# Second attention of a four-layer kernel: fp16 halves of three turned blocks on GpSimd, V and gate bias emptied by ACT

**Profiler page.** One profiled execution on the slowest core, in us unless ns is written; L12 is line 12 of the kernel. 1 busy time (PEld: TensorE's weight loads), 2 busy tenths in 40 slices (PEclk: granted clock), 3 DMA queues, 4 the chain that ended last, 5 costly groups with the idle time before them and its releaser, 6 DMA issues. The chain is left out here.

```text
span 1570.0 us, 37779 instructions
## 1 busy us (share of the span) xinstructions
PE 1412.7 (90%) x12163; PEld 804.4 (51%) x12163; DVE 1129.1 (72%) x2584; ACT 990.6 (63%) x2128; POOL 831.0 (53%) x1009
## 2 busy tenths in 40 slices
PE   5999999999999999999978999888888888887835
PEld 3666666666666666666646776522332332332215
DVE  5657666675766667676587888888888888888833
ACT  2666665666666666666647888747677677675722
POOL 4676777677677767767765445621222231231633
PEclk8999999999999999999989999979999999999968
DMA  6100000000010001001000000131111111111201
GB/s 196 30 22 22 27 23 20 20 27 20 20 27 20 20 22 26 20 20 27 20 18 2 0 0 5 44 83 45 45 34 39 42 34 47 39 32 56 57 8 34
DMA packets 74396, 50.83 MB, mean 32 GB/s; under 512 B 31099, under 2 KB 63728, under 8 KB 74192
## 3 DMA queue, kind: packets, MB, share of 16 engines
q1 hardware_dynamic: 71232, 45.70, 10.7%
q10 hardware_dynamic: 1760, 3.02, 0.6%
q0 software_dynamic: 1344, 1.33, 0.3%
HBM read 38.18 MB, written 13.28 MB: 33 GB/s over the span
## 5 line engine op out<-in xcount | busy, mean ns | idle before, releaser
L620 ACT ACTIVATE prob<-score_ps,nmax 128x512 f32<-128x512 f32 (+3 forms) x512 | 266.8, 528 | 149.6 <-DVE nmax L692 149.6
L692 DVE TENSOR_REDUCE nmax<-score_ps 128x1 f32<-128x512 f32 (+3 forms) x512 | 225.2, 482 | 184.5 <-PE score_ps L498 179.5
L1988 DVE TENSOR_REDUCE a_nm<-a_s 128x1 f16<-128x512 f32 x512 | 323.9, 686 | 41.6 <-PE a_s L1824 38.8
L1946 ACT ACTIVATE a_pt<-a_st 128x1024 f32<-128x1024 f32 x256 | 261.7, 1024 | 123.2 <-PE a_st L1828 122.5
L1824 PE MATMUL a_s<-a_kop,a_qop 64*128 64x512 f16 x512 | 184.9, 402 | 61.0 <-DVE a_nm L1988 54.4
L510 PE MATMUL pt_ps<-ident,prob 128*128 128x128 f32 x1280 | 182.8, 273 | 2.6 <-ACT pt L629 1.4
L629 ACT ACTIVATE pt<-pt_ps 128x512 f32<-128x512 f32 (+1 forms) x192 | 102.9, 536 | 123.7 <-PE pt_ps L510 123.7
L1828 PE MATMUL a_st<-a_qop,a_kop 64*128 64x512 f16 x512 | 174.9, 394 | 0.0
L1860 PE MATMUL a_pv<-a_pt,a_vaug 128*32 128x256 f32 x2048 | 166.0, 396 | 7.6 <-ACT a_pvs L1951 5.7
L817 POOL TENSOR_SCALAR_AFFINE_SELECT k_h<-k 64x512 f16<-64x512 f32 x130 | 80.7, 621 | 171.6 <-ACT k L653 159.1
L510 PEld LDWEIGHTS pt_ps<-ident,prob 128*128 128x128 f32 x1280 | 145.7, 141 | 35.2 <-ACT pt L629 1.6
(11 more groups left out here) (389 smaller groups left out, 3118.6 us busy)
## 6 DMA issues: line engine op xcount, KB each, us to landing
r_bc<-r_parts SPq DMA_DIRECT2D x128, 128.0 KB, 2.8
a_qop<-q_parts SPq DMA_DIRECT2D x64, 64.0 KB, 1.9
a_kop<-k_parts SPq DMA_DIRECT2D x64, 64.0 KB, 1.9
e_w<-in_L_ffn_w_dram SPq DMA_DIRECT2D x16, 256.0 KB, 3.1
x_tok<-in_L_attn_input_dram SPq DMA_DIRECT2D x4, 512.0 KB, 13.3
r_parts<-rsum SPq DMA_DIRECT2D x128, 2.0 KB, 2.1
q_parts<-a_q_h SPq DMA_DIRECT2D x16, 128.0 KB, 2.3
k_parts<-a_k_h SPq DMA_DIRECT2D x16, 128.0 KB, 2.3
```

The lines of the kernel that those rows point to most:

```text
L620: ins = nc.scalar.activation(prob[h][:, P_OFF[c]:P_OFF[c] + w], score_ps[u][:, col:col + w], ACT.Exp, bias=nmax[h][:, c:c + 1], accum_out= ...
L692: ins = nc.vector.tensor_reduce(nmax[h][:, c:c + 1], score_ps[u][:, col:col + P * (c + 1)], AX.X, ALU.max, negate=True)
L1946: nc.scalar.activation(pt[kc % 2][r][:, :, :], st_ps[r][:, :, :], ACT.Exp, scale=1.0 / SC).then_inc(exp_done[r], 1)
L1988: nc.vector.tensor_reduce(nm[g % 2][:, c, hh:hh + 1], s_ps[j][:, :], AX.X, ALU.max, negate=True).then_inc(max_done[j], 1)
```

**Starting point.**

| | before |
|---|---|
| runs, median of 3 (lowest to highest) | 1573.88 us (1572.33 to 1574.44) |
| profiled execution: its time, its span | 1571.84 us, 1570.0 us |
| busy share of the span: PE, DVE, ACT, POOL | 90%, 72%, 63%, 53% |
| of 1230 to 1295 us, inside the middle batches: PE, DVE, ACT, POOL busy | 55.05, 55.26, 45.97, 19.35 of 65 us |
| granted clock there | 1.00 |
| one middle batch, from one a_ct_l (1224.22) to the next (1282.26) | 58.04 us |

**Computes.**

```python
mixed_q, mixed_k, mixed_v = x @ wq + bq, x @ wk + bk, x @ wv + bv
glo = mean(mixed_q, axis=1, keepdims=True)
c = tanh(mixed_q @ wfq + bfq + (glo @ wfg + bfg))          # glo @ wfg: the gate bias
P = sigmoid(sum(c * up)) * S;  Z = sigmoid(sum(c * uz)) * S   # for each head
G = -(j - P) ** 2 * 2.0 / Z ** 2
probs = softmax(q @ k.T / sqrt(D) + G)
x = layernorm(x + (probs @ v) @ wo + bo)
logits = x @ gate_w                                        # the router of the fourth layer
```

**Modification.** ACT copies each of the three turned blocks once in fp32 into xs, and GpSimd makes the high half from it (affine_select, as a conversion) and then the low half. ACT also empties V and the gate bias. The steps Q, ctx3 and CT move to other half slots, and TensorE waits for GpSimd's halves. In the preparation of batch 0 the tokens are split as before. Left out below are the plumbing of returned functions and the semaphore's name.

```diff
@@ -1314,11 +1314,11 @@
 PARTS = 7 * 16
 ZERO_PARTS = 8
 PREP = ["XT", "Q", "K", "GB", "F", "PZ", "CF", "V"]
-MIDDLE = {4: "nm0", 8: "nm1", 9: "CT", 10: "OUT", 12: "nm2", 13: "RX", 15: "RD"}
-END = {0: "ctx1", 1: "XT", 2: "Q", 3: "RC", 4: "ctx2", 5: "K", 6: "GB", 7: "F", 8: "ctx3", 9: "PZ", 11: "CF", 12: "ctx0",
+MIDDLE = {3: "Q", 4: "nm0", 7: "ctx3", 8: "nm1", 10: "OUT", 12: "nm2", 13: "RX", 15: "RD"}
+END = {0: "ctx1", 1: "XT", 3: "RC", 4: "ctx2", 5: "K", 6: "GB", 7: "F", 8: "CT", 9: "PZ", 11: "CF", 12: "ctx0",
        13: "V", 14: "RL", 15: "nm3"}
-FIRST_MIDDLE = {4: "nm0", 8: "nm1", 12: "nm2"}
-FIRST_END = {4: "XT", 5: "Q", 6: "K", 7: "GB", 8: "F", 9: "PZ", 11: "CF", 12: "ctx0", 13: "V", 15: "nm3"}
+FIRST_MIDDLE = {4: "nm0", 6: "Q", 8: "nm1", 12: "nm2"}
+FIRST_END = {4: "XT", 6: "K", 7: "GB", 8: "F", 9: "PZ", 11: "CF", 12: "ctx0", 13: "V", 15: "nm3"}
 SLOTS = 4 * G
 EXPS_AT = {("last", 1): 0, ("tail", 0): 1, ("tail", 15): 2}
 CHOSEN_AT = {("last", 2): 0, ("tail", 1): 1, ("tail", 15): 2}
@@ -1442,15 +1442,19 @@
             def run(kind, b, nb):
                 if name == "F":
                     pe.wait_ge(q_split, nb + 1)
+                elif kind != "prep0":
+                    pe.wait_ge(xt_hi, 2 * nb + 1)
                 shared(kind, b, name)
                 nc.tensor.matmul(misc[:, :], w_h[:, k, :], xh[:, :], start=True, stop=False)
                 nc.tensor.matmul(misc[:, :], w_l[:, k, :], xh[:, :], start=False, stop=False)
                 nc.tensor.matmul(misc[:, :], w_h[:, k, :], xl[:, :], start=False, stop=True).then_inc(misc_mm, 1)
             return run
 
-        def rows(name, k, xh, xl):
+        def rows(name, k, xh, xl, halved=None):
 
             def run(kind, b, nb):
+                if name == "OUT":
+                    pe.wait_ge(halved, 2 * nb + 2)
                 shared(kind, b, name)
                 for c in range(QC):
                     cs = slice(c * P, (c + 1) * P)
@@ -1493,6 +1497,18 @@
                 nc.scalar.activation(dst[:, :], misc[:, :], ACT.Copy).then_inc(signal, 1)
             return run
 
+        def turned(name):
+            def run(kind, b, nb):
+                used(kind, b, name)
+                nc.scalar.activation(xs[:, :, :].rearrange("p c d -> p (c d)"), misc[:, :], ACT.Copy).then_inc(misc_out, 1)
+            return run
+
+        high_of_tokens = high("XT", xt_h, xt_hi)
+        turned_tokens = turned("XT")
+
+        def tokens(kind, b, nb):
+            (high_of_tokens if kind == "prep0" else turned_tokens)(kind, b, nb)
+
         def queries(kind, b, nb):
             act.wait_ge(q_split, nb)
             used(kind, b, "Q")
@@ -1505,6 +1521,15 @@
             used(kind, b, "K")
             nc.scalar.activation(k32[:, :], misc[:, :], ACT.Identity, bias=bk_s[:, :], scale=K_SCALE).then_inc(misc_out, 1)
 
+        def gate_bias(kind, b, nb):
+            used(kind, b, "GB")
+            nc.scalar.activation(gbias[:, :], misc[:, 0:1], ACT.Identity, bias=bf[:, :], scale=1.0 / S).then_inc(misc_out, 1)
+
+        def values(kind, b, nb):
+            act.wait_ge(vaug_done, G * nb)
+            used(kind, b, "V")
+            nc.scalar.activation(v32[:, :], misc[:, :], ACT.Copy).then_inc(misc_out, 1)
+
         def gates(kind, b, nb):
             used(kind, b, "F")
             nc.scalar.activation(c32[:, :], misc[:, :], ACT.Tanh, bias=gbias[:, :]).then_inc(misc_out, 1)
@@ -1520,28 +1545,18 @@
             used(kind, b, "CF")
             nc.scalar.activation(coef_t[:, :], misc16[:, 0:S], ACT.Copy).then_inc(misc_out, 1)
 
-        return used, high, {"XT": high("XT", xt_h, xt_hi), "Q": queries, "K": keys, "F": gates, "PZ": sigmoids,
-                            "CF": coefficients}
+        return used, turned, {"XT": tokens, "Q": queries, "K": keys, "GB": gate_bias, "F": gates, "PZ": sigmoids,
+                            "CF": coefficients, "V": values}
 
     def dve_steps(dve):
         def used(kind, b, name):
             dve.wait_ge(misc_mm, use(kind, b, name) + 1)
 
-        def low(name, hi, lo, signal):
-            def run(kind, b, nb):
-                used(kind, b, name)
-                dve.wait_ge(signal, nb + 1)
-                nc.vector.tensor_tensor(lo[:, :], misc[:, :], hi[:, :], ALU.subtract).then_inc(misc_out, 1)
-            return run
-
-        def values(kind, b, nb):
-            dve.wait_ge(vaug_done, G * nb)
-            used(kind, b, "V")
-            nc.vector.tensor_copy(v32[:, :], misc[:, :]).then_inc(misc_out, 1)
-
-        def gate_bias(kind, b, nb):
-            used(kind, b, "GB")
-            nc.vector.scalar_tensor_tensor(gbias[:, :], misc[:, 0:1], 1.0 / S, bf[:, :], ALU.mult, ALU.add).then_inc(misc_out, 1)
+        def tokens(kind, b, nb):
+            if kind == "prep0":
+                used(kind, b, "XT")
+                dve.wait_ge(xt_hi, 1)
+                nc.vector.tensor_tensor(xt_l[:, :], misc[:, :], xt_h[:, :], ALU.subtract).then_inc(misc_out, 1)
 
         def centres(kind, b, nb):
 
@@ -1564,6 +1579,20 @@
                                         pattern=[[1, S]], channel_multiplier=0).then_inc(pool_steps, 1)
                 pool.wait_ge(pool_steps, 2 * nb + at)
                 nc.gpsimd.tensor_tensor(lo[:, :], src[:, :], hi[:, :], ALU.subtract).then_inc(done, 1)
+            return run
+
+        def halves(name, hi, lo, signal, made, at):
+
+            def run(kind, b, nb):
+                if kind == "prep0":
+                    return
+                pool.wait_ge(misc_out, use(kind, b, name) + 1)
+                pool_gate(nc, m, slice(0, P), at)
+                src = xs[:, :, :].rearrange("p c d -> p (c d)")
+                nc.gpsimd.affine_select(out=hi[:, :], in_=src, compare_op=ALU.is_ge, fill=0.0, base=0,
+                                        pattern=[[1, S]], channel_multiplier=0).then_inc(signal, 1)
+                pool.wait_ge(signal, 2 * nb + made)
+                nc.gpsimd.tensor_tensor(lo[:, :], src, hi[:, :], ALU.subtract).then_inc(signal, 1)
             return run
 
         def values(nb, g):
@@ -1893,6 +1922,7 @@
                 mm.then_inc(misc_mm, 1)
 
             def router(kind, b, cb):
+                pe.wait_ge(r.rx_hi, 2 * cb + 2)
                 shared(kind, b, "RL")
                 for c in range(QC):
                     cs, o = slice(c * P, (c + 1) * P), misc[:, c * E1:(c + 1) * E1]
@@ -1914,7 +1944,7 @@
                 return run
 
             schedule(pe, {"RX": rows_t, "RL": router, "RC": counts("RC"), "RD": counts("RD"), **turns, "scores": scores, "value": value,
-                          "ctx": context, "nm": maxima_t, "CT": context_t, "OUT": rows("OUT", 4, ct_h, ct_l)})
+                          "ctx": context, "nm": maxima_t, "CT": context_t, "OUT": rows("OUT", 4, ct_h, ct_l, ct_hi)})
 
         @block.scalar
         def _(act):
@@ -1924,6 +1954,8 @@
             def slot(kind, b, at):
                 if at == 0 and kind in ("first", "middle"):
 
+                    if kind == "middle":
+                        act.wait_ge(misc_out, use(kind, b, "ctx1"))
                     nc.scalar.activation(xs[:, :, :].rearrange("p c d -> p (c d)"), m_flat(m.x)[:, ds((b + 1) * S, S)],
                                          ACT.Copy).then_inc(xs_in, 1)
 
@@ -1933,7 +1965,18 @@
                     act.wait_ge(r.shifted, h + 1)
                     nc.scalar.activation(r.expo[:, hs, :], r.logit[:, hs, :], ACT.Exp).then_inc(r.exps_done, 1)
 
-            used, high, turns = prep.act(act)
+            used, turned, turns = prep.act(act)
+
+            def copied(name):
+                copy = turned(name)
+
+                def run(kind, b, cb):
+                    if name == "RX" or kind != "middle":
+                        act.wait_ge(ct_hi if name == "RX" else r.rx_hi, 2 * (cb + 1) if name == "RX" else 2 * cb)
+                    else:
+                        act.wait_ge(xt_hi, 2 * (b + 1) + 1)
+                    copy(kind, b, cb)
+                return run
 
             def exponentials(r, head, unit):
                 if not unit:
@@ -1956,8 +1999,8 @@
                 used(kind, b, f"nm{g}")
                 nc.scalar.activation(nm_t[g % 2][:, :], misc16[0:G, 0:S], ACT.Copy).then_inc(misc_out, 1)
 
-            schedule(act, {"RX": high("RX", xr_h, r.rx_hi), "setup": setup, "slot": slot, **turns, "scores": exponentials, "group_end": group_end, "nm": maxima,
-                           "CT": high("CT", ct_h, ct_hi)})
+            schedule(act, {"RX": copied("RX"), "setup": setup, "slot": slot, **turns, "scores": exponentials, "group_end": group_end, "nm": maxima,
+                           "CT": copied("CT")})
 
         @block.vector
         def _(dve):
@@ -2082,7 +2125,7 @@
                 if (kind, at) in CHOSEN_AT:
                     choose(CHOSEN_AT[kind, at])
 
```

(17 more changed lines are left out.)

**Effect.** Change in run time: -0.38%.

| | before | after |
|---|---|---|
| runs (5 each), median (lowest to highest) | 1572.72 us (1569.85 to 1574.44) | 1566.68 us (1564.59 to 1567.29) |
| ratio, 95% interval | | 0.9962 (0.9951 to 0.9973) |
| profiled execution: span | 1570.0 us | 1565.5 us |
| six middle batches, first maxima of batch 1 to those of batch 7 | 349.2 us | 342.5 us |

What follows compares the result with a forecast made beforehand. The second attention's middle batch (58 us) was taken as bound by the path between DVE's maxima and TensorE's next scores, in 32 half slots. 1573.9 less 20 in the batches plus 3 in the tail gave 1557 us, range 1547 to 1569.

Steps and rivals of the forecast that it cites:

- 20 us gained in the batches: Second attention: 17 us gained over six middle batches and 3 us in the first and the last.
- 3 given back in the tail: Tail: GpSimd's halves are not hidden, about 2.0 us for 0.69 on the context and 1.9 later on the router's block.
- a middle batch gains 2.8 us: Second attention, each middle batch: 0.7 to 0.9 us for each of three turned blocks, perhaps 0.3 for V.
- That DVE's extra work lies on the path, and each block gives 0.7 to 0.9 us: Middle batches: subtractions and waits for ACT's copies delay DVE's maxima; removal gains 0.7 to 0.9 us, not 1.2 to 1.7.
- The context's block: Turned context in each batch: DVE waits 0.61 us for ACT's copy before a_ct_l; gain about 0.7 to 0.9 us.
- V gives 0.3 us a batch, the gate bias nothing: Moving both off DVE: V adds perhaps 0.3 us a batch since its matmuls stay, the gate bias nothing.
- The new places of Q, ctx3 and CT: Schedule puts Q, OUT and router at least two half slots later, over 3 us, hiding GpSimd's 2.0 us; no cost counted.
- GpSimd's halves are hidden but in the tail, which gives back 3 us: GpSimd's 2.0 us for both halves, after a 0.6 copy, is hidden by the schedule; the tail loses 3 us.
- The rival of the forecast: TensorE stalls on GpSimd's halves or ctx3, ACT delays exponentials: 28 us back, 1585 us; chance of slower 0.08.

**Why the gain was a third of what was forecast.**

The forecast was 1557 us: 20 us gained in the batches, 3 given back in the tail. Measured were 1566.68, 6.0 us under the kernel before (ratio 0.9962). The steps in turn:

*The main cause.* The forecast held that a middle batch gains 2.8 us: 0.7 to 0.9 for each of the three turned blocks, 0.3 for V, and nothing for the moved steps. This sum is the step that failed. At full clock a middle batch gained 1.49 us (58.04 to 56.55), which leaves 8 us missing over six of them. Time taken from DVE came back as DVE's wait for TensorE: in such a batch DVE lost 4.9 us (2.6 of work and 2.3 of wait for ACT's copies), and its waits for new scores and for PZ's result rose by 3.5 (4.6 to 7.2 us and 0.3 to 1.2). The forecast counted such a return only within the half slot of each block, and not in the one behind it. Term by term:

*That DVE's extra work lies on the path, and each block gives 0.7 to 0.9 us.* Right for two, and a little more than forecast. At full clock the half slot of the tokens went from 2.97 to 2.04 us, and that of the router's block from 2.50 to 1.51.

*The context's block.* Its half slot fell by 1.29 us (2.50 to 1.21), but the next rose by 0.89 (2.53 to 3.42), so that 0.40 is left. In that next half slot DVE needs the result of PZ: matmuls of TensorE, then an exponential of ACT. Before, TensorE did its scores and the product with V while DVE stood waiting for ACT's copy; they were done when the low half came, and DVE went from the low half to PZ's result in 1.5 us (1224.91 to 1226.39). Now the same work follows on DVE's maxima (1274.99), as a_s, product with V and PZ one after another, and PZ's result is used only at 1277.36, 2.4 us later. Two kernels separate the parts. With the new engines and no step moved, this half slot was 3.17 us, so 0.64 of the 0.89 come from the work and wait taken from DVE. With the steps moved and the engines as before it was 3.42, since the wait for ACT's copy then stood half a slot earlier. With half of PZ's matmuls left out it fell by 0.42 us in the changed kernel and by 0.38 in the kernel before: this chain sets it in both, and what the change laid open is the work ahead of PZ.

*V gives 0.3 us a batch, the gate bias nothing.* V's half slot did not fall against the kernel before, it rose by 0.13 us (1.79 to 1.92). With V and the gate bias back on DVE it was 2.21: taking V away gave 0.29, as forecast, but the wait taken out of the router's half slot ahead had come back there with 0.42. The gate bias's half slot was the same either way. With both put back on DVE the kernel was 4 to 5 us slower, of which the half slots explain 2.

*The new places of Q, ctx3 and CT.* The forecast gave them no cost. In the kernel before, moving them alone cost 8.3 us (ratio 1.0056). With the new engines they cost 0.35 us a middle batch: the batch took 56.20 us with the old places and 56.55 with the new ones. Against the kernel before, Q beside nm0 cost 0.36, and ctx3 ahead of F 0.51, of which 8 END gave 0.18 back. What they buy is the last batch, where with the old places TensorE waited 2.4 us longer for the context; over the whole of that batch 1.3 us of this are left.

The terms add up to the measured batch: 0.93 for the tokens, 0.40 for the context, 0.99 for the router's block, less 0.13 at V, 0.36 for Q and 0.33 for ctx3, is 1.50.

*The clock.* It was not in the forecast. In five of the six middle batches after, and in one before, the granted clock fell to 0.50 (1.2 GHz) for 3.4 us in slots 10 to 12. After, those batches took 0.3 to 0.9 us longer than the one without; before, four of the six took 58.04 us, the one with the fall 59.16 and the last 57.87. By batch lengths the falls took 3.2 us after against 1.1 before. Windows of the kernel after, around one fall, the stretches before it first:

```profile
core 0: us, PE busy (x) PEld busy (x) DVE busy (x) ACT busy (x) POOL busy (x), PEclk, DMA share, GB/s
1221.20:1224.40 3.20, 1.95 (x23) 0.78 (x20) 3.12 (x14) 1.72 (x3) 2.77 (x10) 1.00 0.00 0
1224.40:1227.00 2.60, 1.72 (x16) 0.54 (x16) 2.42 (x6) 1.02 (x2) 2.21 (x8) 1.00 0.00 0
1227.00:1230.40 3.40, 3.40 (x26) 0.99 (x25) 3.17 (x8) 2.18 (x4) 1.82 (x4) 0.50 0.00 0
```

and the same steps before, where the clock stayed:

```profile
1227.40:1230.50 3.10, 1.88 (x22) 0.70 (x19) 3.02 (x14) 1.61 (x3) 2.75 (x10) 1.00 0.00 0
1230.50:1233.10 2.60, 1.69 (x16) 0.54 (x16) 2.44 (x6) 1.02 (x2) 2.21 (x8) 1.00 0.00 0
1233.10:1236.50 3.40, 2.92 (x32) 1.11 (x30) 3.38 (x8) 3.14 (x5) 1.82 (x4) 1.00 0.00 0
```

Ahead of it TensorE was busy for 3.67 of 5.8 us, and before for 3.57 of 5.7, so that these stretches alone don't tell the two apart. With half of PZ's matmuls left out of the kernel before the clock fell in all six, though TensorE had less to do. Why it falls more often is open. The Trainium skill, page "TensorE: Matmul & The Clock Gate", section "Part 1: The HAM clock gate (the "warmup" mystery)", names two levels, 1.2 and 2.4 GHz, set by how busy the engine is; the two values of these rows, 0.50 and 1.00, agree.

*GpSimd's halves are hidden but in the tail, which gives back 3 us.* Right for the middle batches, where no wait of TensorE for them is among the rows (with the old places it did for 0.2 us a batch, at Q), and right in the tail: 3.1 us (38.64 against 35.55 from the last maxima to the last slots), as TensorE waited there 2.8 us for the context's low half and 3.3 for the router's, and 1.5 for each before. Missed was the last batch, in which the forecast had a gain and 0.9 us were lost. There GpSimd issues scatters, one every 1.3 us, and the router's halves stood behind them. The changed kernel, timeline of 1466 to 1476 us:

```profile
1468.36 0.60 ACT L1503 ACTIVATE a_xs<-a_misc 128x512 f32<-128x512 f32 x1 [0.16 <-PE a_misc L1921]
...
1469.60 0.97 POOL L2187 DMA_INDIRECT slot_rows<-x_rows,r_to_slot  x1 [0.30 <-issue]
...
1470.87 0.97 POOL L2187 DMA_INDIRECT slot_rows<-x_rows,r_to_slot  x1 [0.30 <-issue]
...
1471.86 0.21 POOL L130 TENSOR_TENSOR gate<-mhalf 128x1 f32<-128x1 f32 x1
...
1473.92 0.18 PE L1929 MATMUL a_misc<-r_wg_h,a_xr_h 128*128 128x8 f16 x1 [1.60 <-POOL a_xr_l L1595]
```

GpSimd's part began only 2.9 us after ACT's copy was done (1468.96 to 1471.86), and the half slot of the router's matmuls took 3.45 us instead of 1.64. Beside that the last batch lost 0.87 us to a fall of the clock at 1459.1 us, which the kernel before does not have, and 0.8 to ctx3, against 1.29 and 0.99 gained in the half slots of the context and the router's block. With the context and the router's block of the last batch and of the tail split by ACT and DVE as before the kernel took 1562.54 us, 4.1 less. The tail was 3.0 us shorter, and the last batch 0.6, which is less than its fall of the clock: so in the last batch GpSimd's part of the splits costs nothing on balance. The Trainium skill, page "GPSIMD Engine Reference", section "4.1 Engine selection", calls GpSimd about 2x slower for operations of two inputs; here its subtraction took 1.16 us and DVE's 0.69, a factor of 1.7, a little below that. In this kernel it also works from a copy in SBUF, which took ACT 0.60 us.

The profiled spans add up: 0.8 us gained ahead of the first maxima (at 1017.6 us before and 1016.9 after), 2.2 in the first batch, 6.7 in the middle ones; 0.9 lost in the last, 3.1 in the tail, 1.2 behind it, which is not placed: 4.5 us.

*The rival of the forecast,* TensorE stalled by GpSimd in all batches for 28 us, did not come about: in the middle batches no such wait is among the rows. Nor did ACT hold the exponentials back: with V and the gate bias taken from it no half slot of a middle batch was shorter by more than 0.01 us.

**What to carry to other kernels.**

Where two engines pass work to and fro, what is taken from one is gained only up to the next arrival from the other: for each wait that goes, follow what the other engine did meanwhile, and count that as the new length. Read the step behind too, since a result that used to be ready may now be waited for. And look at each phase on its own: a queue that has slack in the loop can be full in the last round, where the same move costs time.

**What the hardware showed.**

- The granted clock of the changed kernel fell to 0.50 for 3.4 us at a time within stretches in which TensorE was mostly busy (3.67 of the 5.8 us ahead of one fall), and the falls lay about 58.0 us apart (1110.9, 1169.0, 1227.0 us, and 1339.6, 1397.6), while the batches were 57 us long.
- Two executions of the same instructions ahead of the second attention, of the kernel before and of the one with only the steps moved, reached its first maxima at 1017.6 and 1020.5 us. In the later one the granted clock was at 0.50 for 3.4 us once more, at 851 us, and the stretch at 0.50 that began at 810 us was 17.1 us long instead of 13.7.
- GpSimd's indirect DMAs were issued 1.28 us apart (1451.69 and 1452.97, in the changed kernel with the old places), and GpSimd's part of the context, whose copy was done at 1451.93, began at 1453.96, behind them.
